# The token term of an attention output, added by a transposing matmul instead of a plain one

**Profiler page.** One profiled execution on the slowest core, in us unless ns is written; L12 is line 12 of the kernel. 1 busy time (PEld: TensorE's weight loads), 2 busy tenths in 40 slices (PEclk: granted clock), 3 DMA queues, 4 the chain that ended last, 5 costly groups with the idle time before them and its releaser, 6 DMA issues. The chain is left out here.

```text
span 1184.0 us, 23775 instructions
## 1 busy us (share of the span) xinstructions
PE 1083.5 (92%) x8048; PEld 532.3 (45%) x8048; DVE 878.6 (74%) x2004; ACT 779.7 (66%) x1691; POOL 323.0 (27%) x379
## 2 busy tenths in 40 slices
PE   5999999999999999999999999999888952799995
PEld 2223333333333343333333333333666642799994
DVE  4889889888988988997888898870577753355555
ACT  2167777777877777777787787778567431355563
POOL 4131041031113104103101310035225556244450
PEclk7599999999999999999999999999999875799996
DMA  5519008305503700820650470000611111222227
GB/s 132 112 47 171 22 2 179 58 8 126 112 2 79 144 16 22 177 41 1 140 98 2 92 128 3 1 20 1 158 29 33 32 33 54 57 69 69 68 60 290
DMA packets 66204, 85.53 MB, mean 72 GB/s; under 512 B 15544, under 2 KB 48952, under 8 KB 64552
## 3 DMA queue, kind: packets, MB, share of 16 engines
q1 hardware_dynamic: 60744, 72.91, 28.2%
q0 software_dynamic: 4320, 8.89, 2.2%
q10 hardware_dynamic: 1024, 2.23, 0.6%
HBM read 57.08 MB, written 26.65 MB: 71 GB/s over the span
## 5 line engine op out<-in xcount | busy, mean ns | idle before, releaser
L733 DVE TENSOR_REDUCE neg_half<-slot 128x1 f32<-128x512 f32 x1024 | 634.4, 683 | 102.6 <-PE slot L508 85.3
L647 ACT ACTIVATE probs<-ring 128x512 f32<-128x512 f32 x1024 | 528.8, 602 | 136.9 <-PE ring L517 134.6
L517 PE MATMUL ring<-stack_q,stack_k 50*128 50x512 bf16 (+1 forms) x2048 | 420.9, 383 | 2.0
L559 PE MATMUL acc<-probs,v_sb 128*32 128x512 f32 x2048 | 273.6, 606 | 0.0
L517 PEld LDWEIGHTS ring<-stack_q,stack_k 50*128 50x128 bf16 (+1 forms) x2048 | 152.4, 93 | 257.9 <-issue 110.7
L510 PE MATMUL slot<-twin_k,twin_q 48*128 48x512 bf16 x512 | 183.5, 393 | 20.0 <-DMA twin_q<-parts_dram 12.0
L508 PE MATMUL slot<-stack_k,stack_q 48*128 48x512 bf16 x512 | 162.7, 393 | 2.8 <-DVE neg_half L733 2.8
L1581 ACT ACTIVATE zt<-bank,b_of 128x128 f32<-128x128 f32 x284 | 81.2, 369 | 86.5 <-PE bank L1549 64.8
L423 POOL CAST m_parts<-neg_max 128x16 bf16<-128x16 f32 x32 | 6.3, 198 | 380.5 <-DVE neg_max L739 380.5
L1524 POOL DMA_INDIRECT rows_tok<-zt,x_in x71 | 68.3, 962 | 88.8 <-DVE zt L1609 86.3
L510 PEld LDWEIGHTS slot<-twin_k,twin_q 48*128 48x128 bf16 x512 | 47.7, 94 | 95.0 <-DVE neg_half L733 73.0
(11 more groups left out here) (161 smaller groups left out, 1121.3 us busy)
## 6 DMA issues: line engine op xcount, KB each, us to landing
parts_dram<-parts SPq DMA_DIRECT2D x30, 384.0 KB, 5.7
stack_k<-parts_dram SPq DMA_DIRECT2D x16, 384.0 KB, 6.1
stack_q<-parts_dram SPq DMA_DIRECT2D x32, 192.0 KB, 7.3
x_in<-rows_in SPq DMA_DIRECT2D x71, 64.5 KB
xp<-in_x SPq DMA_DIRECT2D x8, 512.0 KB, 4.7
stack_k<-parts_dram SPq DMA_DIRECT2D x16, 256.0 KB, 3.8
xr<-in_x SPq DMA_DIRECT2D x8, 512.0 KB, 4.1
out<-zt SPq DMA_DIRECT2D x16, 256.0 KB, 2.1
```

Source lines behind the costliest of these rows:

```text
L517: return pe.matmul(out[:, :], stack_k[s % STACK_BUFS][rows, h, kt * P:(kt + 1) * P], stack_q[s % STACK_BUFS][rows, half, h, :], start=star ...
L559: mm = pe.matmul(acc[32 * h:32 * h + 32, :], v_sb[s // G % 2][:, kt, s % G * HG + h, :], probs[:, j % PROBS, h, :], start=(kt == 0), stop= ...
L647: act.activation(probs[:, j % PROBS, h, :], ring[n % S_BANKS][:, :], ACT.Exp).then_inc(s_empty[n % S_BANKS], 1)
L733: dve.tensor_reduce(neg_half[q % 2][:, half, k:k + 1], slot[n % M_BANKS][:, :], AX.X, ALU.max, negate=True).then_inc(m_empty[n % M_BANKS], 1)
```

**Old kernel.**

- median of 3 runs: 1170.01 us (1169.22 to 1171.02)
- span of the profiled execution: 1184.0 us
- PE busy: 1083.5 us, 92% of the span
- DVE busy: 878.6 us, 74%
- ACT busy: 779.7 us, 66%
- POOL busy: 323.0 us, 27%

**Task.**

```python
tokens = x.reshape(B, C, N).transpose(0, 2, 1)
qkv = (tokens @ w_proj + b_proj).reshape(B, N, NUM_HEADS, 3 * HEAD_DIM)
q, k, v = jnp.split(qkv, 3, axis=-1)
attn = jnp.einsum('bihd,bjhd->bijh', q, k) * SCALE
attn = jax.nn.softmax(attn, axis=2)
res = jnp.einsum('bijh,bjhd->bihd', attn, v).reshape(B, N, NUM_HEADS * HEAD_DIM)
out = res @ w_out + b_out + tokens
```

**Change tried.** One argument is added. The matmul that adds the tokens is marked as a transpose; operands, place in the order, accumulation flags and semaphores stay as they are.

```diff
--- before.py
+++ after.py
@@ -625,7 +625,7 @@
                         tok = (2 * k + q) * P
                         dst = out[:, q * C:(q + 1) * C]
                         pe.matmul(dst, o_n[:, k // 2, tok % HALF:tok % HALF + P], w_o[:, :], start=True, stop=False)
-                        mm = pe.matmul(dst, xr[:, tok:tok + P], ident[:, :], start=False, stop=True)
+                        mm = pe.matmul(dst, xr[:, tok:tok + P], ident[:, :], start=False, stop=True, is_transpose=True)
                     mm.then_inc(s_fill[0], 1)
```

**Effect.** New time over old: 0.9945, so faster.

The changed kernel took 1164.93 us (median of 4 runs, 1163.16 to 1167.04), the kernel before 1170.51 (4 runs, 1169.22 to 1171.37). The ratio is 0.9945, 95% interval [0.9926, 0.9963]: 5.6 us faster where 7.5 were forecast, and the forecast's 0.9936 lies within the interval.

The account below looks back on a forecast made before the run. PE's queue was taken to set the pace in the attention. Thirty jobs (6.8 us) and the tail (0.7 us) made 7.5 us, so 1170.0 - 7.5 = 1162.5 us, range 1160.0 to 1167.0.

Parts of the forecast that it names:

- A pass goes, and a transpose costs 0.110 us: In each token addition of the `out` jobs, one transpose pass of 0.110 us replaces a matmul pair of 0.223 us.
- Thirty jobs at 0.226 us, 6.8 us: Thirty `out` jobs ahead of the tail, two additions each, save 0.226 us a job, 6.8 us together.
- Nothing absorbs it: Behind each `out` job, DVE and ACT idle long enough to start earlier with PE, so the whole saving comes through.
- Rivals 2 and 3: Accumulating flag saves no pass, 1170.0 us, 3%; half the saving absorbed where DVE or ACT is late next, 1165.9, 8%.
- The tail, 0.7 us: Last two `out` jobs, at the low clock: twelve passes instead of sixteen, the last starting 0.7 us earlier.
- The stretch behind the barrier only moves: The 347 us after the barrier only start earlier, unchanged to within a us or two.
- Rival 1: PE stops at 128 mode changes around the transposes, 0.10 us each, 12.8 us: kernel slower at 1175.3 us; 4%.
- Rival 5: A transpose costs half of what was read, saving 3.5 us more over 64 places: 1159.0 us; 2%.
- Rival 4: Fewer tail passes keep the clock low past the barrier, losing up to 2.2 us in the middle stage: 1164.7; 8%.

Follow-up runs that it names:

- no_tokens: Changed kernel without the matmul that adds the tokens, so they are missing from the output: 1156.15 us, ratio to the kernel before 0.9872.
- four_more: Changed kernel with four more transposes in each `out` job, into columns nobody reads: 1174.48 us, ratio to the kernel before 1.0029.
- before_again: The kernel before, unchanged, run for a second trace: 1167.39 us.
- again: The changed kernel as it is, timed in more executions: 1165.41 us, ratio to the kernel before 0.9946.
- tokens_first: Changed kernel with its two products' order turned, the transpose beginning the group and the plain product accumulating: 1161.32 us, ratio to the kernel before 0.9925.
- four_tiles: Changed kernel with one `out` job for four token tiles in place of two jobs for two: 1167.14 us, ratio to the kernel before 0.9974.
- four_tiles_late: four_tiles with its statistics moved behind the `proj` and `v` jobs: 1164.45 us, ratio to the kernel before 0.9946.
- fill_tail_turn: fill_tail with its fill as transposes, the same number of passes, instead of plain products: 1161.96 us, ratio to the kernel before 0.9927.
- fill_tail: Changed kernel with idle PE in the tail filled with plain identity products nobody reads: 1160.29 us, ratio to the kernel before 0.9914.
- fill_tail_2: fill_tail run once more, beside other runs on the same chip: 1162.25 us, ratio to the kernel before 0.9937.
- fill_tail_plain: The kernel before, with plain additions, given the same tail fill as fill_tail: 1170.02 us, ratio to the kernel before 0.9999.
- best: four_tiles_late together with the plain tail fill: 1161.88 us, ratio to the kernel before 0.9918.

**Why the prediction was right.**

**A pass goes, and a transpose costs 0.110 us.** Right, also where it accumulates between plain passes, which no trace had shown. The factor against the pair is 2, as rows 5 had said; the Trainium skill's factor of 4 ("TensorE: Matmul & The Clock Gate", Terms) does not hold here either.

**Thirty jobs at 0.226 us, 6.8 us.** Right to 0.1 in the first pair of traces: 6.89 us in the jobs column, 0.230 a job. Over all pairs it is 6.7 to 7.3, so the last tenth is luck.

**Nothing absorbs it.** Right, and it holds well beyond the change's size: 6.39 us less in no_tokens, 11.75 more in four_more. The reading rested on DVE's and ACT's idle time just behind each job, not on their shares of the span. The 262 holds of weight loads for DVE took nothing from the saving, as argued. Rivals 2 and 3 fall with it.

**The tail, 0.7 us.** A little high. With the clock alike it is 4.99 - 4.45 = 0.54 with a low clock and 3.58 - 3.12 = 0.46 with a full one. One small thing was wrong: I let the last pass have 0.275 us with the clock just risen, and it had 0.421, since the twelve passes now ended before the rise. The rest of the 0.7 held: the last pass starts 2.48 us behind the first instead of 3.16.

**The stretch behind the barrier only moves.** The 347 us that were to stay were 333.5. That was the trace of before, not the change: before_again has 331.0. Its first trace held DVE four times for 14.7 us in the middle stage on something outside the core's engines, and PE 23.7 us for the first `x_in` where before_again and after have 15.7. Waits of the kernel before:

```profile
DVE t_all L1325 <- remote: 14.7, 4, 3.8
...
PE bank L1541 <- DMA x_in<-rows_in: 23.7, 1, 23.7
```

In before_again and in the kernel after, there is no such hold of L1325, and PE waits:

```profile
PE bank L1541 <- DMA x_in<-rows_in: 15.7, 1, 15.7
```

The rest column is 17.5 us longer in that first trace. Counted from the first L1016, PE comes to its wait for `x_in` 7.2 us later, waits 8.1 us longer, and takes 2.2 us more behind it. The 8.1 us are SyncE's: ahead of `x_in` it starts eight transfers of `tails`, with a register load from SBUF before each (L983), and they took twice as long in the first trace (the first row below) as in before_again (the second) and in the trace after (8.15):

```profile
991.54 16.19 SPq L984 DMA_DIRECT2D rows_in<-tails  x8
...
982.34 8.14 SPq L984 DMA_DIRECT2D rows_in<-tails  x8
```

Of the holds of DVE no more than the 7.2 us can have reached PE by then, and that it was they that made PE late is argued, not shown. What held DVE and SyncE is not known, nor why the rest is 2.4 us longer in the trace after than in before_again. The sum did not use that stretch, so it took no harm.

**Rival 1 (a stop at each change of mode)** is out: no record in the job is longer, and the kernel is not slower. **Rival 5** is out with the 0.110 us. **Rival 4 (the clock given back)** describes something real, and is not refuted. The clock does fall behind the barrier, and the middle column then loses 1.4 to 3.0 us, where the rival had up to 2.2. It can do so in the kernel before as well, and a fill of transposes holds it up as well as one of matmuls. But all six traces with fewer passes in the tail than before and no fill have that low stretch (after, again, tokens_first, no_tokens, four_tiles, four_tiles_late), the kernel before has it in one of two, and four_more, with more passes in the tail, doesn't have it. That is the order which "transposes take passes out of the tail" would give; the traces are too few to tell it from chance.

**7.5 forecast, 5.6 measured.** With the same passes missing the gain was 5.6, 6.3 and, with 1.4 us more from the head, 8.7 us, each with an interval of some 2 to 2.5 us on either side; 7.4, and for the last 7.4 + 1.4, lies in each. The medians are rough for a reason that the single times show: the six of tokens_first are three from 1159.19 to 1159.37 and three from 1163.28 to 1164.95, with none between. From the first job to L1099, where the program is quiet, pairs with the clock alike in the tail give 690.79 - 683.36 = 7.43 (both with a low clock in the tail), 689.74 - 682.04 = 7.70 (both with a full one) and 7.26 (both filled). I take the size as confirmed to some tenths of a us up to the barrier. Whether the whole-kernel gain is a us or two less for the clock, as rival 4 has it, can't be told from these runs.

**What to carry to other kernels.**

A float32 product with an identity is a transpose, and marking it so took half its time on PE here (0.223 to 0.110 us at 128 by 128), inside an accumulating group too; begin the group with it where the pass before is of another kind. Judge whether a saving comes through by the idle time of the neighbours directly behind the edited place. And when a change is smaller than the scatter of whole runs, cut two traces at the same instructions: the untouched parts wander, and the changed one shows its size to some tenths of a microsecond, given more than one trace of each.

**What was not expected.**

Much of the difference between traces goes with the clock, at three places. (The rest column, which moves by 5.2 us without the first trace, was not taken apart.) One place is early: the step from the first L559 of step 0 to that of step 1 takes 49.7 us (before_again), 51.0 (before, after) or 54.3 (no_tokens, fill_tail_turn), and these stretches of before_again, after and fill_tail_turn show the clock beside it (whether it makes the step longer, or PE's pauses there bring both, is not shown):

```profile
60.00:90.00 30.00, 28.13 (x202) 8.64 (x201) 27.04 (x47) 20.73 (x41) 11.26 (x16) 1.00 0.21 56
```

```profile
60.00:90.00 30.00, 27.72 (x187) 8.01 (x184) 25.82 (x43) 19.69 (x39) 10.91 (x14) 0.94 0.19 50
```

```profile
60.00:90.00 30.00, 27.57 (x163) 7.63 (x161) 21.97 (x37) 16.36 (x33) 11.25 (x15) 0.85 0.07 14
```

The second is the tail (up to 1.4 us), the third behind the barrier: from some 2 us after the first L1099 to 6 or 7 us after it, in four_tiles_late to 9 (1.4 to 3 us: 43.75 against 45.17 to 46.78). In these places PE pauses or has paused; with the pauses of the tail filled, none of the five traces (fill_tail, fill_tail_2, fill_tail_turn, fill_tail_plain, best) had a low stretch there. Eight traces without a fill had one in the tail or behind the barrier; only four_more had none.
